# Two PSUM slots for the row maxima, a ring of single banks for the scores: the first attention's scratch banks divided anew

### What does this kernel compute?

```python
# first layer, per batch of 1024 rows, D = 128, 16 heads of 8
scores = einsum('bihd,bjhd->bhij', q, k) * scale * lam
attn = softmax(scores, axis=-1)
out = einsum('bhij,bjhd->bihd', attn, v)
# group norm of each head, @ Wo + bo, residual, layer norm
# then a window attention and a mixture of 32 experts, top 4
```

### What does the change do?

Maxima from block 14 on use two slots of their own (banks 0 to 3). Scores use a ring of the single banks 6, 4 and 5; each step takes two places in it, one for each head, and the transposes of the shifts and of the outputs of units 5 and 11 take places too. The exponential of a step is two instructions of 512 columns, not one of 1024, up to step 112; the last 16 steps go by pairs of banks as before. The maxima run 16 steps ahead, not 14. One bank (7) accumulates the outputs of units 0 to 13, and units 14 and 15 have one each, so that the outputs are turned in five portions, not four. One of the groups of filler matmuls ahead of the loop has 8, not 5.

```diff
-M_AHEAD = 14
 HELPED = 7
+HEAD = 2 * HELPED
+M_AHEAD = 16
+TAIL = STEPS - M_AHEAD
...
-STACK_WARM, START_WARM = (2, 5, 1, 5), 6
+STACK_WARM, START_WARM = (2, 8, 1, 5), 6
...
-RAW_AT, SHIFT_AT, O_TURN_AT, O_COPY_AT, INVERT_AT = 2, 4, 5, 6, 8
+RAW_AT, SHIFT_AT, O_TURN_AT, INVERT_AT = 2, 2, 5, 10
...
-OUT_BANK = [6] * 6 + [7] * 6 + [6, 7, 6, 7]
-OUT_HALF = [u % 2 for u in range(12)] + [0, 0, 1, 1]
-OUT_START = (0, 6, 12, 13, 14, 15)
-SHIFT_BANK = [6] + [13 - OUT_BANK[u - 1] for u in range(1, UNITS)]
+OUT_BANK = [7] * 14 + [6, 7]
+OUT_HALF = [u % 2 for u in range(14)] + [0, 0]
+OUT_START = (0, 6, 12, 14, 15)
...
-TURNS = (5, 11, 14, 15)
-TURN_BANK_OF = (6, 7, 6, 7)
+TURNS = (5, 11, 13, 14, 15)
+O_TURN_2_AT, O_TURN_3_AT = STEPS - 11, STEPS - 3
+
+M_BANK, S_BANKS, TAIL_BANK = (0, 2), (6, 4, 5), (0, 2, 4)
+
+S_RING = []
+for _i in range(TAIL):
+    S_RING += [("s", _i, 0), ("s", _i, 1)]
+    _u, _kt = divmod(_i, TILES)
+    if _u + 2 < UNITS and _kt == SHIFT_AT:
+        S_RING.append(("shift", _u + 1, 0))
+    if _u - 1 in TURNS[0:2] and _kt in (O_TURN_AT, O_TURN_AT + 1):
+        S_RING.append(("turn", TURNS.index(_u - 1), _kt - O_TURN_AT))
+S_AT = {x: n for n, x in enumerate(S_RING)}
+
+
+def ring_bank(kind, n, part=0):
+
+    return S_BANKS[S_AT[kind, n, part] % len(S_BANKS)]
+
+
+def shift_bank(u):
+    return 6 if u in (0, UNITS - 1) else ring_bank("shift", u)
+
...
+        def m_slot(b):
+            at = SLOT_BANK[b % SLOTS] if b < HEAD else M_BANK[b % 2]
             return ps[:, at:at + 2, :]
 
-        def slot_free(pe, item):
-
-            before = item - SLOTS
-            if before < 0:
+        def m_free(pe, b):
+
+            if b >= HEAD + 2:
+                pe.wait_ge(z["m_read"], b - 2 - HEAD + 1)
+            elif b >= HEAD:
+                pe.wait_ge(z["m_helped"], (HEAD - 2, HEAD)[b - HEAD])
+            elif b >= SLOTS and (b - SLOTS) % 2 == 0:
+                pe.wait_ge(z["m_over"], b - SLOTS + 2)
+            elif b >= SLOTS:
+                pe.wait_ge(z["m_helped"], b - SLOTS + 1)
+
+        def ring_free(pe, kind, n, part=0):
+
+            at = S_AT[kind, n, part] - len(S_BANKS)
+            if at < 0:
+                if S_BANKS[at] == 6:
+                    pe.wait_ge(z["shiftT_sb"], 1)
+                else:
+                    pe.wait_ge(z["m_over"], HEAD)
...
-            elif before < 2 * HELPED:
-                pe.wait_ge(z["m_helped"], before + 1)
-            elif before in M_ITEM:
-                pe.wait_ge(z["m_read"], M_ITEM.index(before) - 2 * HELPED + 1)
+            kind, n, part = S_RING[at]
+            if kind == "s":
+                pe.wait_ge(z["e_done"], 2 * n + part + 1)
+            elif kind == "shift":
+                pe.wait_ge(z["shiftT_sb"], n + 1)
             else:
-                pe.wait_ge(z["e_done"], S_ITEM.index(before) + 1)
+                pe.wait_ge(z["o_read"], 2 * n + part + 1)
 
...
 
             def raw(u):
                 n = TURNS.index(u)
                 act.wait_ge(z["pv_done"], TILES * (u + 1))
                 if n:
-                    act.wait_ge(z["oT_ps"], n)
-                nc.scalar.copy(o_raw[:], ps[:, TURN_BANK_OF[n], :]).then_inc(z["o_raw_done"], 1)
-
-            def o_copy(u):
+                    act.wait_ge(z["oT_ps"], 2 * n)
+                nc.scalar.copy(o_raw[:], ps[:, OUT_BANK[u], :]).then_inc(z["o_raw_done"], 1)
+
+            def o_copy(u, part):
                 n = TURNS.index(u)
-                act.wait_ge(z["oT_ps"], n + 1)
+                act.wait_ge(z["oT_ps"], 2 * n + part + 1)
                 if n:
                     act.wait_ge(z["o_all"], 3 * n)
-                nc.scalar.copy(o_split[:].rearrange("p x c -> p (x c)"), ps[:, TURN_BANK_OF[n], :]).then_inc(z["o_read"], 1)
+                at = slice(256 * part, 256 * part + 256)
+                nc.scalar.copy(o_split[:].rearrange("p x c -> p (x c)")[:, at], ps[:, ring_bank("turn", n, part), at]).then_inc(z["o_read"], 1)
 
             for n in range(HELPED):
                 exceed(n)
...
-                    extras.setdefault(TILES * u + O_COPY_AT, []).append((o_copy, u - 1))
-                if u + 2 < UNITS:
-                    extras.setdefault(TILES * u + SHIFT_AT, []).append((shift_out, u + 1))
             for i in range(STEPS):
+                u, kt = divmod(i, TILES)
+                if u - 1 in TURNS[0:2] and kt == RAW_AT:
+                    raw(u - 1)
                 act.wait_ge(z["s_ready"], i + 1)
                 if i >= E_RING:
                     act.wait_ge(z["pv_done"], i - E_RING + 1)
-                nc.scalar.activation(e_ring[:, i % E_RING], slot(S_ITEM[i]), ACT.Exp).then_inc(z["e_done"], 1)
-                for step, u in extras.get(i, ()):
-                    step(u)
+                if i < TAIL:
+                    for a in range(2):
+                        nc.scalar.activation(e_ring[:, i % E_RING, a, :], ps[:, ring_bank("s", i, a), :], ACT.Exp).then_inc(z["e_done"], 1)
+                else:
+                    at = TAIL_BANK[(i - TAIL) % 3]
+                    nc.scalar.activation(e_ring[:, i % E_RING], ps[:, at:at + 2, :], ACT.Exp).then_inc(z["e_done"], 2)
+                if u + 2 < UNITS and kt == SHIFT_AT:
+                    shift_out(u + 1)
+                if u - 1 in TURNS[0:2] and kt in (O_TURN_AT, O_TURN_AT + 1):
+                    o_copy(u - 1, kt - O_TURN_AT)
 
             act.wait_ge(z["gn_norm"], 1)
...
             def raw(u):
+                n, columns = TURNS.index(u), 512 if u == UNITS - 3 else 256
+                v.wait_ge(z["pv_done"], TILES * (u + 1))
+                v.wait_ge(z["oT_ps"], min(2 * n, n + 3))
+                v.tensor_copy(o_raw[:, 0:columns], ps[:, OUT_BANK[u], 0:columns]).then_inc(z["o_raw_done"], 1)
+
+            def normalise(u):
+
                 n = TURNS.index(u)
-                v.wait_ge(z["pv_done"], TILES * (u + 1))
-                v.wait_ge(z["oT_ps"], n)
-                v.tensor_copy(o_raw[:], ps[:, TURN_BANK_OF[n], :]).then_inc(z["o_raw_done"], 1)
-
-            def normalise(u):
-
-                n, qc = TURNS.index(u), u % 2
-                v.wait_ge(z["oT_ps"], n + 1)
-                v.wait_ge(z["o_all"], 6)
-                turned = ps[:, TURN_BANK_OF[n], :].rearrange("p (x c) -> p x c", c=32)
-                v.reciprocal(o_inv[:, :, 0:1], turned[:, :, DH:DH + 1]).then_inc(z["o_last"], 1)
-                v.wait_ge(z["o_last"], 3 * (n - 2) + 1)
-                for r in range(2):
-                    x = slice(8 * r, 8 * r + 8)
-                    v.tensor_tensor(o_all[:, 4 * qc:4 * qc + 4, 6 + r, :, :], turned[:, x, 0:DH].rearrange("p (t a) c -> p t a c", a=2),
-                                    o_inv[:, x, 0:1].rearrange("p (t a) c -> p t a c", a=2).broadcast_to([P, 4, 2, DH]), ALU.mult).then_inc(z["o_last"], 1)
-
-            for u in late:
-                invert(u)
+                pair, first, tiles = (6, 0, TILES) if u == UNITS - 3 else (7, 4 * (u % 2), 4)
+                v.wait_ge(z["oT_ps"], n + 4)
+                if n == 2:
+                    v.wait_ge(z["o_all"], 6)
+                turned = ps[:, OUT_BANK[u], 0:64 * tiles].rearrange("p (x c) -> p x c", c=32)
+                v.reciprocal(o_inv[:, 0:2 * tiles, 0:1], turned[:, :, DH:DH + 1]).then_inc(z["o_last"], 1)
+                v.wait_ge(z["o_last"], 2 * (n - 2) + 1)
+                v.tensor_tensor(o_all[:, first:first + tiles, pair, :, :], turned[:, :, 0:DH].rearrange("p (t a) c -> p t a c", a=2),
+                                o_inv[:, 0:2 * tiles, 0:1].rearrange("p (t a) c -> p t a c", a=2).broadcast_to([P, tiles, 2, DH]), ALU.mult).then_inc(z["o_last"], 1)
+
+            raw(UNITS - 3)
+            normalise(UNITS - 3)
             raw(UNITS - 2)
             normalise(UNITS - 2)
 
...
-                item = S_ITEM[i]
-                slot_free(pe, item)
+                if i < TAIL:
+                    for a in range(2):
+                        ring_free(pe, "s", i, a)
+                elif i < TAIL + 2:
+                    pe.wait_ge(z["m_read"], STEPS - HEAD - 1 + i - TAIL)
+                else:
+                    pe.wait_ge(z["e_done"], 2 * max(i - 2, TAIL))
                 for a in range(2):
                     rows = slice(HALF_ARRAY * a, HALF_ARRAY * a + HEAD_ROWS + 2)
-                    m = mm(slot(item)[:, a, :], k_stack[rows, pair, kt * P:(kt + 1) * P], q_stack[rows, pair, 512 * qc:512 * qc + 512], start=True, stop=True)
+                    bank = ring_bank("s", i, a) if i < TAIL else TAIL_BANK[(i - TAIL) % 3] + a
+                    m = mm(ps[:, bank, :], k_stack[rows, pair, kt * P:(kt + 1) * P], q_stack[rows, pair, 512 * qc:512 * qc + 512], start=True, stop=True)
                 m.then_inc(z["s_ready"], 1)
...
-                pe.wait_ge(z["e_done"], i + 1)
+                pe.wait_ge(z["e_done"], 2 * i + 2)
                 if kt == 0 and u in OUT_START:
 
-                    pe.wait_ge(z["shiftT_sb"], u + 1)
-                    if u == 12:
```

(115 more changed lines are left out.)

### What does the profiler show before the change?

One profiled execution on the slowest core, in us unless ns is written; L12 is line 12 of the kernel. 1 busy time (PEld: TensorE's weight loads), 2 busy tenths in 40 slices (PEclk: granted clock), 3 DMA queues, 4 the chain that ended last, 5 costly groups with the idle time before them and its releaser, 6 DMA issues.

```text
span 291.5 us, 6260 instructions; the slowest of 8 cores (287.6 to 291.5 us)
## 1 busy us (share of the span) xinstructions
PE 273.9 (94%) x2321; PEld 125.0 (43%) x2321; DVE 231.2 (79%) x467; ACT 202.9 (70%) x348; POOL 75.3 (26%) x128
## 2 busy tenths in 40 slices
PE   7999899999999989999999999988977999999992
PEld 2334222322222323223223232455546476899991
DVE  0758799999989889999998970358799854989772
ACT  2767688888888878888888899512488953865420
POOL 8040000000030082133200700015477631522100
PEclk9999999999999999999999999999979999999998
DMA  6463223442773000000000000003600000076400
GB/s 154 152 200 134 81 59 118 111 124 77 201 188 92 1 6 0 3 1 3 3 1 3 0 3 5 0 0 81 230 0 3 0 3 0 7 233 236 146 0 18
DMA packets 19945, 19.48 MB, mean 67 GB/s; under 512 B 2936, under 2 KB 16904, under 8 KB 19912
## 3 DMA queue, kind: packets, MB, share of 16 engines
q1 hardware_dynamic: 18796, 18.43, 21.3%
q10 hardware_dynamic: 1120, 0.66, 0.9%
HBM read 15.70 MB, written 3.31 MB: 65 GB/s over the span
## 4 chain that ended last, share of the span: by engine, by line
PE 72%; issue 9%; DVE 7%; DMA 4%; ACT 4%; POOL 3%; SPq 1%; POOLq 0%; DVEq 0%; ACTq 0%
PE ps L719 23%; PE ps L699 13%; PE ps L681 11%; PE ps_w L1275 3%; PE ps_w L1259 2%; PE ps L647 2%; PE ps L639 2%; PE ps_w L1241 2%; PE ps_e L1693 2%; DMA w_attn<-in_w_attn 1%; ACT probs L1058 1%; PE ps_w L1289 1%; DMA q_stack<-qk_rows 1%; PE ps_e L1676 1%; PE ps_e L1680 1%
## 5 line engine op out<-in xcount | busy, mean ns | idle before, releaser
L422 ACT ACTIVATE e_ring<-ps 128x1024 f32<-128x1024 f32 x128 | 129.7, 1027 | 23.5 <-PE ps L699 19.7
L526 DVE TENSOR_REDUCE neg_parts<-ps 128x2 f32<-128x1024 f32 x114 | 135.3, 1219 | 7.3 <-PE ps L681 4.9
L719 PE MATMUL ps<-e_ring,v_stage 128*32 128x256 f32 x1024 | 81.4, 391 | 0.0
L681 PE MATMUL ps<-k_stack,q_stack 48*128 48x512 bf16 x256 | 49.0, 383 | 1.8 <-DMA q_stack<-qk_rows 1.0
L699 PE MATMUL ps<-q_stack,k_stack 50*128 50x512 bf16 x256 | 49.5, 386 | 0.7 <-DMA q_stack<-shiftT 0.7
L699 PEld LDWEIGHTS ps<-q_stack,k_stack 50*128 50x128 bf16 x256 | 12.2, 92 | 52.1 <-issue 29.7
L719 PEld LDWEIGHTS ps<-e_ring,v_stage 128*32 128x32 f32 x1024 | 20.3, 108 | 31.2 <-issue 28.7
L281 POOL CAST shift<-neg_top 128x8 bf16<-128x8 f32 x15 | 2.8, 189 | 99.7 <-DVE neg_top L492 86.5
L681 PEld LDWEIGHTS ps<-k_stack,q_stack 48*128 48x128 bf16 x256 | 12.4, 93 | 24.4 <-ACT e_ring L422 13.0
L1527 ACT ACTIVATE silu<-ps_e 128x256 f32<-128x256 f32 x32 | 12.3, 385 | 14.6 <-PE ps_e L1680 14.5
L1058 ACT ACTIVATE probs<-probs,bias 128x256 f32<-128x256 f32 x32 | 15.9, 500 | 3.5 <-DVE bias L1133 3.4
(11 more groups left out here) (226 smaller groups left out, 373.4 us busy)
## 6 DMA issues: line engine op xcount, KB each, us to landing
w_raw<-in_L_ffn_W_up SPq DMA_DIRECT2D x6, 512.0 KB, 7.5
share_all<-share_rows SPq DMA_DIRECT2D x6, 512.0 KB, 4.8
w_down<-in_L_ffn_W_down SPq DMA_DIRECT2D x4, 512.0 KB, 5.8
qk_rows<-parts SPq DMA_DIRECT2D x4, 384.0 KB, 3.1
k_stack<-qk_rows SPq DMA_DIRECT2D x14, 96.0 KB
q_stack<-qk_rows SPq DMA_DIRECT2D x14, 96.0 KB
qk_rows<-parts SPq DMA_DIRECT2D x4, 256.0 KB, 3.3
parts<-in_L_ffn_W_up SPq DMA_DIRECT2D x4, 256.0 KB, 5.8
```

The lines of the kernel that those rows point to most:

```text
L422: nc.scalar.activation(e_ring[:, i % E_RING], slot(S_ITEM[i]), ACT.Exp).then_inc(z["e_done"], 1)
L526: v.tensor_reduce(neg_parts[:].rearrange("p r t c a -> p (r t c) a")[:, at, :], slot(M_ITEM[b]), AX.X, ALU.max, negate=True).then_inc(z["m ...
L681: m = mm(slot(item)[:, a, :], q_stack[rows, pair, q0:q0 + P], k_stack[rows, pair, 512 * c:512 * c + 512], start=True, stop=not less)
L719: m = mm(ps[row:row + 32, bank, at:at + 256].rearrange("p (t q) -> p t q", t=2), v_stage[:, kt, 2 * V_ORDER.index(pair) + a, :], e, start= ...
```

### How long did it take before?

| | us |
|---|---|
| median of 3 runs (lowest to highest) | 296.72 (293.92 to 297.77) |
| the profiled execution: time | 293.27 |
| the profiled execution: span of the slowest core | 291.5 |
| TensorE busy | 273.9 (94%) |
| VectorE busy | 231.2 (79%) |
| ScalarE busy | 202.9 (70%) |
| GpSimd busy | 75.3 (26%) |

### What happened to the run time?

Slower: a run takes 1.5% more time than it did.

| | before | after |
|---|---|---|
| median, us (lowest to highest) | 295.32 (293.43 to 297.77), 4 runs | 298.66 (297.28 to 299.55), 4 runs |
| ratio to before | | 1.015, 95% interval 1.0098 to 1.0201 |
| span of the slowest core, profiled execution | 291.5 | 295.5 |
| spans of the eight cores in it | 287.6 to 291.5 | 293.2 to 295.5 |
| TensorE / VectorE / ScalarE busy | 273.9 / 231.2 / 202.9 | 273.9 / 231.2 / 209.5 |

The kernel became slower by 1.5%. The engines' busy time hardly changed; only ScalarE has 6.6 us more. So the loss is waiting, and the question is where.

What follows compares the result with a forecast made beforehand. The prediction took VectorE's reductions to bound the loop from 36 to 172 us. Its terms, -3 for the maxima's slots, +1.3 for the end and -0.6 for the last output, gave about -2.3 us: 294.4 us, range 290.5 to 299.5.

Steps and rivals of the forecast that it cites:

- the sign: Whole kernel: the change was to make it faster, by about 2.3 us.
- At the start: Start of the loop: block 16 waits for its DMA until 32.50 us in either kernel; two more steps of lead gain nothing.
- At the end: After the last reduction: ScalarE alone sets the pace, and one to two more exponentials add 1.3 us.
- VectorE sets the pace, 1.219 us a step: Loop, 36 to 172 us: VectorE's 110 reductions take 1.219 us each against a step of 1.236 us.
- the idle 5.7 us: Loop: VectorE's idle time before reductions, the most that separate maxima slots could give back; 3 us was counted.
- The ring's own loop takes 1.08 us and holds: Loop: half an exponential, next scores and next exponential take 0.58 + 0.44 + about 0.06 = 1.08 us, within the step.
- The ring's stall at a shift, 0.5 us a unit, is hidden by VectorE's spare slot: Loop: at a shift the next scores wait for both halves, about 0.5 us once a unit, hidden by VectorE's spare slot.
- The loop term: Loop: separate slots for the maxima were to gain 3 us of VectorE's idle time.
- ScalarE has room for two halves: Loop: two exponentials of 512 columns cost about 1.16 us on ScalarE, within a step of 1.22 us.
- The prediction's rival: Loop: ScalarE needs about 1.27 us a step and replaces VectorE as limit, 303 us; slower by over 2% given 0.11.
- The shorter last output, 0.6 us: End of the kernel: the last output has 256 columns to copy and turn, not 512, saving about 0.6 us.

Runs made afterwards that it cites:

- run 16: Not a follow-up run: the words come from "run 16 steps ahead", the lead of the maxima in the changed kernel, 14 before.

### Why was the prediction wrong?

The forecast was a gain of 2.3 us, to 294.4 us. The kernel took 298.66 us where it had taken 295.32, ratio 1.015 (1.0098 to 1.0201). The time lies within the stated range of 290.5 to 299.5, but the sign was wrong.

**The main cause is the lead:** the row maxima now run 16 steps ahead of the scores, not 14. Put alone into the old kernel it made the cores 3.8 us slower (mean span of the cores that held their clock: 293.9 us against 290.1). Taken back in the changed kernel, with the shift's step that goes with it, it left 295.07 us against 294.75 by the slowest core, ratio 1.0017 (0.9976 to 1.0058), though the whole ring stayed. By the mean span that kernel still took 291.5 us against 289.5, so the ring costs 2.0 us of its own; the changed kernel took 295.05. The lead costs in two places.

- *At the start* the prediction said that block 16, the first block of the longer lead, waits for its DMA in either kernel "and now holds the first scores back too", and yet gave this no term in its sum. The block did start at the same time, 32.41 us against 32.50. The step that failed is what stands behind it: TensorE takes its work in order, so the six filler matmuls and the first scores were now caught behind that wait. After 3.4 us with 0.39 us of work its granted clock was 0.58 over the next 3.6 us, and the recorded five fillers took 2.29 us, not the 1.24 of the run where they were ahead of the block. The Trainium skill's page "TensorE: Matmul & The Clock Gate", part 1, says that the throttled clock is the engine's default and that activity releases it, and gives 426.7 ns from start to start of 512-column matmuls at 1.2 GHz and 215.7 ns at 2.4. The trace agrees: the fillers' weight loads are 0.43 us apart after (33.34, 33.77), and before six fillers took 1.47 us, which is 0.22 apart. With only the fillers moved ahead of block 16 the cores took 292.2 us, not 295.05. Block 16 to the first closed unit is 11.24 us before, 13.69 after, 10.77 with the fillers moved. This was priced at zero and measured 2.45 us.
- *At the end* the prediction allowed 1.3 us for one to two more exponentials after the last maxima. The mechanism was right and its size short: last maxima to last exponential took 15.97 us, not 13.77, so 2.2 us. The lead alone gave 15.61 in the old kernel; with the lead taken back the changed kernel had 14.54, so 1.4 us of the 2.2 are the lead's and 0.8 the ring's.

**VectorE sets the pace, 1.219 us a step.** This step fell. In the changed kernel reductions start 1.17 us apart, while each is still recorded as 1.223 us long: records of neighbours overlap, so the mean duration is no floor. In the pairs recorded as 2.35 us the second starts 2.35 - 1.22 = 1.13 us after the first, so slots of their own had more to give than the idle 5.7 us from which I took 3. By the trace the old step of about 1.21 us came from TensorE's order and the shared slots: in about every second step the weights of the maxima waited some 0.3 us for an exponential to free their slot (12.7 us in 45 waits), which set the maxima back by some 0.2 us. No run tested this by itself. The Trainium skill's page "Vector Engine (DVE) Microarchitecture Reference", section 5.2, puts an instruction at 1.0417 ns a column plus about 75 ns once queued instructions overlap. By that a reduction of 1024 columns would take 1.14 us, an estimate; the 1.13 us of the traces agree.

**The ring's own loop takes 1.08 us and holds.** It doesn't: it is what sets the pace after the change, by the order of times in the trace. First half of an exponential to the next scores to the next exponential was priced at 0.58 + 0.06 + 0.44 us and measured 0.60 + 0.14 + 0.43 = 1.17 us. That is above the 1.13 us that VectorE needs, and ScalarE, too, waits in it.

**The ring's stall at a shift, 0.5 us a unit, is hidden by VectorE's spare slot.** Size right, conclusion wrong. Scores came 1.65 us apart there, not 1.17, so 0.48 us, and nothing hid it, because the loop of exponentials and scores that sets the pace has no slack to catch up in. A unit took 8 x 1.17 + 0.48, about 9.85 us, against 9.70 to 9.75 before. With the shifts' places left out, and their transposes with them, it took 9.36 and the kernel 290.94 us, 0.9883 of before. So the ring does make steps faster, and the shifts' places take back more than that. The loop term, forecast as a gain of 3 us, was a loss of 1.8 on a core without other waits (127.83 us before, 129.66 after): 1.1 us in nine ordinary units, the rest around the units in which outputs are turned.

**ScalarE has room for two halves.** Right, and the price of 2 x 0.58, taken from a copy of that shape, was too high: the second half starts 0.49 us after the first, and the mean of 0.58 is the pace of the ring, not that of ScalarE. The halves still cost: alone, in the old kernel, they made the cores 2.5 us slower (292.6 against 290.1). By the trace the maxima there wait 0.37 us for their slot, not 0.30; no run tested that. The prediction's rival, in which ScalarE replaces VectorE as the limit at 1.27 us a step, was right that the limit moves; but the new limit is the ring's loop, and a unit with its stall comes to 9.85 / 8 = 1.23 us a step.

**The shorter last output, 0.6 us.** Right: last exponential to variance took 5.79 us, not 6.44.

The sum as measured by stretches is 2.45 + 1.83 + 2.20 - 0.65 = 5.8 us on a core of the old kernel that no late DMA held. The median of the slowest core grew by 3.3 us and the ratio says 4.4. One reason is that cores differed more before (287.6 to 291.5 us) than after (293.2 to 295.5), so the slowest core hides part of it. Another, by the traces, is in the change itself: in four of the eight cores before, the scores waited once, 0.3 to 0.8 us, for the late DMA of a shift, and in no core after, where the shift is turned two steps earlier. The three filler matmuls added ahead of the loop were not tested by themselves; they lie ahead of the stretches of this sum.

### What carries over to other kernels?

Before a block that may wait is moved ahead in an in-order queue, list what now stands behind it: here that was the work meant to fill the wait and keep the clock up. Take an engine's floor from the distance between starts where it is surely not waiting, not from the mean recorded duration. When small transposes share a ring with the main blocks, each place makes the next block wait for one more piece of the block before it (here the second half of an exponential, 0.48 us), and that is paid each time unless the loop has slack to catch up. Compare kernels by the mean span of the cores and by stretches as well as by the slowest core: here the slowest core showed 0.3 of the ring's 2.0 us.

### What did the runs show of the hardware that I had not expected?

- Recorded durations overlap: reductions of 1.22 us start 1.13 us apart at the closest, two exponentials of 512 columns recorded as 0.595 us start 0.49 us apart, and 15 of 1024 columns, each about 1.03 us, fit in 14.14 us, 0.94 from start to start.
- TensorE's granted clock fell from 1.00 to 0.58 behind 3.4 us that held 0.39 us of work. It stayed at 1.00 in the kernel before, where the same stretch held 2.54 us.
- Changing one number of a schedule can leave another out of place: with a lead of 14 and the shift at step 2 a unit took 10.61 us, not 9.85, and the kernel 306.35 us.
